# VectorE takes the ninth head's maximum between the second score mask and the second exponentials' steps

### Which function is being tuned?

```python
def gnn(h, adj):                                  # 2 layers
    for l in range(2):
        m_left, m_right = h @ W_left[l].T, h @ W_right[l].T
        u_left, u_right = (h @ m_left.T) / sqrt(384), (h @ m_right.T) / sqrt(384)
        u = u_left * (upper triangle with diagonal of adj) + u_right * (transposed strict upper triangle)
        e = exp(u) * adj
        ctx = (e / (sum(e) + 1e-10)) @ (h @ W_lin[l].T + b_lin[l])
        h = relu(layer_norm(ctx, ln_a[l], ln_b[l]))
    return h

def attention(x, adj):                            # 12 heads of 32
    q, k, v = split_heads(x @ Wq + bq, x @ Wk + bk, x @ Wv + bv)
    scores = q @ k.T / sqrt(32) + beta * adj
    scores = where(adj > 0, scores, -9e15)
    return softmax(scores) @ v

x = layernorm(x + gnn(x, adj))
x = layernorm(x + attention(x, adj))
```

### Which lines change?

In VectorE's program, the ninth head's step (`heads(8)`, the maximum of head 8) is moved ahead of `mask_exponentials(1)` and `project(1, 4)`. No other engine's program is changed.

```diff
                     mask_exponentials(0)
                     mask_scores(1, 1)
+                    heads(8)
                     mask_exponentials(1)
                     project(1, 4)
-                    heads(8)
                     first_weight(8)
                     heads(9)
                     heads(10)
```

### Where does the old version spend its time?

The page is one execution under the profiler, slowest core; times in us unless marked ns, Lnnn a source line. Parts: engine busy times, 40 slices in busy tenths (PEclk is TensorE's granted clock), DMA queues, the critical chain, the costliest instruction groups (busy, mean ns, idle before and its releaser), DMA issues.

```text
span 1787.4 us, 45614 instructions
## 1 busy us (share of the span) xinstructions
PE 1740.3 (97%) x13338; PEld 1637.8 (92%) x13338; DVE 1395.1 (78%) x4365; ACT 1007.2 (56%) x2860; POOL 562.5 (31%) x774
## 2 busy tenths in 40 slices
PE   7999999999999999999999999999999999999975
PEld 7999999999999999999999999999999999999964
DVE  4878778878778878778878778878778878778873
ACT  3356655556655566655566655566655566655554
POOL 2223233233233233223233323233233333233312
PEclk9999999999999999999999999999999999999987
DMA  5123332223332223232223232223232223232212
GB/s 180 42 66 89 78 83 64 71 70 88 79 82 64 70 69 91 76 85 61 70 72 91 76 85 59 71 72 91 76 81 62 71 73 91 76 81 62 71 47 71
DMA packets 132123, 136.74 MB, mean 77 GB/s; under 512 B 21632, under 2 KB 119680, under 8 KB 132096
## 3 DMA queue, kind: packets, MB, share of 16 engines
q1 hardware_dynamic: 132096, 136.41, 28.6%
HBM read 48.24 MB, written 12.58 MB: 34 GB/s over the span
## 4 chain that ended last, share of the span: by engine, by line
PE 92%; DVE 3%; issue 1%; SPq 1%; ACT 1%; DMA 1%; POOL 0%; DVEq 0%; POOLq 0%; ACTq 0%
PE psum L343 23%; PE psum L345 23%; PE psum L344 23%; PE psum L377 10%; PE psum L393 5%; PE psum L512 5%; PE psum L480 1%; PE psum L469 1%; SPq L280 1%; PE psum L402 1%; DVE scores_sb L1026 0%; DMA probs_sb<-w_gnn 0%; DVE e_hi_sb L883 0%; DVE w_lo_sb L823 0%; DVE u_sb L865 0%
## 5 line engine op out<-in xcount | busy, mean ns | idle before, releaser
L697 ACT ACTIVATE probs_sb<-scores_sb,neg_max_sb 128x256 f32<-128x256 f32 x768 | 382.0, 499 | 138.6 <-DVE neg_max_sb L1026 138.6
L1026 DVE CUSTOM_DVE_ANT_0 scores_sb<-psum,amask_sb 128x256 f32<-128x256 f32 x768 | 288.7, 419 | 113.2 <-PE psum L512 81.7
L343 PE MATMUL psum<-act_hi_sb,w_hi_sb 128*128 128x256 f32 x1152 | 337.0, 293 | 6.2 <-DVE w_lo_sb L823 5.6
L345 PE MATMUL psum<-act_hi_sb,w_lo_sb 128*128 128x256 f32 x1152 | 326.6, 284 | 0.0
L344 PE MATMUL psum<-act_lo_sb,w_hi_sb 128*128 128x256 f32 x1152 | 326.4, 283 | 0.0
L377 PE MATMUL psum<-ident_sb,probs_sb 128*128 128x128 f32 x1536 | 234.7, 279 | 6.8 <-DVE neg_max_sb L1026 4.3
L343 PEld LDWEIGHTS psum<-act_hi_sb,w_hi_sb 128*128 128x128 f32 x1152 | 220.4, 191 | 6.5 <-issue 6.5
L344 PEld LDWEIGHTS psum<-act_lo_sb,w_hi_sb 128*128 128x128 f32 x1152 | 220.7, 192 | 0.0
L345 PEld LDWEIGHTS psum<-act_hi_sb,w_lo_sb 128*128 128x128 f32 x1152 | 220.3, 191 | 0.0
L377 PEld LDWEIGHTS psum<-ident_sb,probs_sb 128*128 128x128 f32 x1536 | 175.5, 141 | 43.2 <-issue 15.4
L618 ACT ACTIVATE probs_t_sb<-psum 128x512 f32<-128x512 f32 x320 | 185.2, 589 | 44.5 <-PE psum L377 44.5
(11 more groups left out here) (111 smaller groups left out, 4467.3 us busy)
## 6 DMA issues: line engine op xcount, KB each, us to landing
qk_stack_sb<-qk_sb SPq DMA_DIRECT2D x1152, 64.0 KB, 2.0
xt_raw_sb<-xt SPq DMA_DIRECT2D x32, 384.0 KB, 3.5
x_rows_sb<-x SPq DMA_DIRECT2D x32, 384.0 KB, 3.0
out<-o_sb SPq DMA_DIRECT2D x32, 384.0 KB, 2.7
adj_rows_sb<-adj SPq DMA_DIRECT2D x32, 256.0 KB, 2.7
adjt_rows_sb<-adjt SPq DMA_DIRECT2D x32, 256.0 KB, 2.6
scores_sb<-w_gnn SPq DMA_DIRECT2D x2, 576.0 KB, 6.6
probs_sb<-w_gnn SPq DMA_DIRECT2D x2, 576.0 KB, 8.1
```

Of the source, the lines that this page charges most:

```text
L343: nc.tensor.matmul(dst, a_hi, b_hi, start=first, stop=False)
L345: return nc.tensor.matmul(dst, a_lo, b_hi, start=False, stop=last)
L697: last = nc.scalar.activation(probs[:, k % 3, i, :], scores[:, k % 3, i, :], ACT.Exp, bias=neg_max[:, k, i:i + 1], scale=-1.0, accum_out=p ...
L1026: last = nc.vector.tensor_tensor_reduce(out=scores[:, h % 3, i, :], in0=ring("qk", h)[:, i * S:(i + 1) * S], in1=amask[:, i, :], scale=-1. ...
```

### What were the times without the change?

| what | us |
|---|---|
| device time, median of 3 runs | 1788.66 (1788.62 to 1789.21) |
| profiled execution, its own time | 1789.24 |
| its span | 1787.4 |
| TensorE matmuls busy | 1740.3 (97%) |
| VectorE busy | 1395.1 (78%) |
| ScalarE busy | 1007.2 (56%) |
| GpSimd busy | 562.5 (31%) |

### What was predicted before the run?

TensorE was taken to bound the kernel; despite the removed gap, its load comes 0.26 us later in 31 graphs, 8 us, so 1788.7 + 8 = 1796.7 us. Predicted: 1796.5 us, between 1790.5 and 1801.5.

### Faster or slower?

Run time went up by 4.5%.

| | before | after |
|---|---|---|
| device time, median (6 runs each) | 1788.93 us | 1869.16 us |
| ratio, 95% interval | | 1.0446 (1.0432 to 1.0459) |
| span of the profiled execution | 1787.4 us | 1867.4 us |
| TensorE matmuls busy | 1740.3 us | 1767.4 us |
| VectorE busy | 1395.1 us | 1441.4 us |

The change makes the kernel 80 us (4.5%) slower; 8 us had been forecast. VectorE has the same instructions and is busy for 46.3 us more. That alone says that some of them became longer.

What follows compares the result with a forecast made beforehand.

Steps and rivals of the forecast that it cites:

- The gap of 0.30 us in front of the eighth head's transposes goes.: On TensorE: the ninth maximum moves from 966.48 to 965.75, is done near 966.45, and the 0.30 us gap goes.
- TensorE is late at the second context product by 0.26 us per graph: First load at about 968.18 instead of 967.92, as VectorE's projection ends at 968.13; 31 x 0.26 = 8 us.
- the 0.17 us from scores to maximum: Estimated time for the ninth head's scores, ended at 965.58, to reach VectorE, whose maximum then runs from 965.75.
- From the start of these steps to the projection's subtraction is 1.13 us, as before.: VectorE's second exponentials' steps, started at 966.45, keep their 1.13 us; the 0.55 us subtraction then ends at 968.13.
- Behind the late load nothing gives the time back.: After the second context product: tenth maximum ends near 968.8, early enough; VectorE's 0.1 us lag goes into later idle times.
- The strongest other side, 1782.5 us.: VectorE finishes the projection before TensorE comes; only the removed gap counts, 31 x 0.2 = 6 us less; faster 0.08.

### Why was the prediction wrong?

The main cause of the measured 80 us: the new order moves VectorE's second exponentials' steps under GpSimd's split of the next graph's input, and VectorE's cast of 128x256 elements, 0.29 us alone, is then held for 1.8 us until GpSimd's subtraction has ended. TensorE waits 2.13 us for what follows the cast, and its clock falls behind that wait in half of the graphs. With GpSimd's split started later the same new order took 1797.3 us in place of 1869.2 us.

The parts, by ratios to the kernel before (1788.9 us):

| part | from, to | us |
|---|---|---|
| order alone | 1.0000 to 1.0053 (new order, split later) | 9.5 |
| VectorE held by GpSimd | 1.0053 to 1.0338 (gap filled with matmuls) | 51 |
| TensorE's clock | 1.0338 to 1.0446 | 19 |

One graph's time, from one start of the second mask's product L865 to the next, gives the same parts without the filled gap: 53.63 us before, 55.6 us in the changed kernel where the clock stayed up, and about 57.0 us in the 15 graphs where it fell. That is 30 x 1.9 = 58 us for order and wait together, and 15 x 1.4 = 21 us for the clock.

Point by point:

- *The gap of 0.30 us in front of the eighth head's transposes goes.* Right: in the graph read after, those loads have no idle time before them.
- *The second exponentials' steps start later by the wait for the ninth head's scores and its maximum, and TensorE is late at the second context product by 0.26 us per graph in spite of the gap removed, 8 us in all.* Right as the price of the order: with the collision taken away, the first load of the second context product came 0.26 us later than before, and 1797.3 us was measured against 1787.0; 1796.5 had been forecast for the change itself. One step to it was read off the wrong wait: the 0.17 us from scores to maximum were taken from the eleventh head, whose maximum waited for ScalarE by its row (968.38, idle for 0.44 us until the probabilities L697). The figure was right all the same; after the change the ninth head's scores end at 950.65 and its maximum starts at 950.81.
- *From the start of these steps to the projection's subtraction is 1.13 us, as before.* This step failed. After the change it is 2.88 us (951.50 to 954.38), because the durations were carried to a moment at which another engine runs. The row of GpSimd's subtraction, 966.90 to 968.73, stood in the same stretch of the trace before, and by the forecast's own sum the cast would start at 966.91, at the same moment. What put it behind GpSimd's start by 0.23 us in the graph read after is the product L879, which GpSimd's cast had held for 0.17 us; in graphs where L879 took 0.42 us GpSimd's split came earlier, and the cast was behind all the same. With the old order and a 1.46 us GpSimd operation put beside the cast, the cast took 1.26 us and the kernel 1830.8 us; so the overlap, not the order, makes most of the loss.
- *TensorE's clock.* The forecast had no term for it, which would have been right without the collision (0.989 before and with the split moved away). Behind the gap, after TensorE's loads had paused for 2.13 us, the granted clock was 0.60 of 2.4 GHz over 3 us, a mixture of the two levels, 1.2 and 2.4 GHz. With eight matmuls put into the gap it was 1.00, and the kernel took 1848.2 us.
- *Behind the late load nothing gives the time back.* Right: with the split moved away a graph took 53.98 us instead of 53.63, a little more than the 0.26 us of the load.
- *The strongest other side, 1782.5 us.* It needed VectorE to be done in time; it wasn't, even with GpSimd out of the way (0.39 us of waiting left in every graph of the loop).

The rows that would have told it were in the trace before. In the pass ahead of the loop the same cast already meets the same subtraction; GpSimd's row and VectorE's:

```profile
54.42 1.90 POOL L1160 TENSOR_TENSOR act_lo_sb<-xt_raw_sb,act_hi_sb 128x768 fp32r<-128x768 f32 x1
```

```profile
54.65 1.82 DVE L883 CAST e_hi_sb<-u_sb 128x256 fp32r<-128x256 f32 x1
```

The spread of the two lines of one shape each says the same (count, then shortest, median and longest in ns):

```profile
L883 DVE CAST e_hi_sb<-u_sb x64: 293/293/1817, 52.1 to 1716.5; 128x256 fp32r<-128x256 f32 x64
L885 DVE TENSOR_TENSOR e_lo_sb<-u_sb,e_hi_sb x64: 424/426/1062, 52.4 to 1717.0; 128x256 fp32r<-128x256 f32 x64
```

The subtraction L885 was held in four graphs of the loop, in which GpSimd's cast L1158 came first; one of them:

```profile
588.37 0.83 POOL L1158 CAST act_hi_sb<-xt_raw_sb 128x768 fp32r<-128x768 f32 x1 [10.73 <-PE psum L345]
588.40 1.06 DVE L885 TENSOR_TENSOR e_lo_sb<-u_sb,e_hi_sb 128x256 fp32r<-128x256 f32 x1
```

With this the sum would have been: the cast ends 0.15 us behind GpSimd's 968.73 (as it does in the pass ahead of the loop: 56.47 behind 56.32), about 968.88; then 0.34 us to the projection's subtraction and 0.55 us for it, 969.77; TensorE at 969.77 instead of 967.92, 1.85 us in the 30 graphs that have a next input, 56 us. Measured for order and wait together: 58 to 60 us. The clock's 19 us would still have been missing.

The Trainium skill, "SBUF — State Buffer", section "Who interferes with whom", states that GpSimd and VectorE share one pair of SBUF ports as an exclusive lock: a VectorE copy or cast in its two-port form, or one with two SBUF inputs against a GpSimd operation that reads SBUF, and "Whoever issues first gets the shared pair for the whole instruction". The traces agree: the cast that started 0.23 us behind GpSimd's subtraction ended 0.15 us after it (1.79 instead of 0.29 us), and a two-input maximum in its place took 1.92 instead of 0.42 us, with 1873.6 us for the kernel.

### What carries over to other kernels?

Before VectorE's work is moved in time, look at what GpSimd does at its new place: a VectorE cast or an operation with two SBUF inputs that starts inside a GpSimd operation lasts until that one ends, whatever its own length. VectorE's operations with one input in PSUM weren't held here: the ninth head's maximum at 951.15, beside GpSimd's cast, took 0.42 us as elsewhere. A line of one shape whose maximum is far above its median (1.82 against 0.29 us) is a sign, even if it is one instance of 64. The held engine is shown as busy and not as waiting, so its lengthened operations have to be looked for. GpSimd's work off the critical path can be held back by one wait: 0.4 us later it cost nothing in the old order (1787.2 against 1787.0 us), and 2.0 us later it saved about 70 us in the new one, with no instruction waiting for it. That should be tried before an order is tuned around it.

### What did the runs show of the hardware?

The engine whose operation starts first isn't held. In the kernel before, VectorE's subtraction L885 starts ahead of GpSimd's cast in most graphs and takes 0.43 us, while GpSimd's cast takes up to 1.02 us instead of 0.82; where GpSimd's cast starts 0.03 us ahead (588.37), the subtraction takes 1.06 us.

The two engines can come to hold each other by turns. When VectorE merely waited for the ninth head's scores, its cast was held by GpSimd's cast (0.90 us instead of 0.29), GpSimd's subtraction then began, and VectorE's next operation was held by that (1.99 us instead of 0.43). Shifting the steps by one wait cost 6.3%, more than the change itself.

The clock reacted to this wait in 15 of 30 graphs and not in the others, with the same instructions: the granted clock was 0.60 in the 3 us behind one gap of 2.13 us, and 1.00 in the 3 us behind one of 1.97 us. Idle time of TensorE can so cost more than itself, here 19 us on top of 51, and useless matmuls in the gap won that back.
